# Routed experts of an attention and mixture-of-experts layer: blocks of 128 rows become pairs of half blocks of 64 rows, with the weights as the stationary operand

**Profile.** One profiled execution on the slowest core, in us unless ns is written; L12 is line 12 of the kernel. 1 busy time (PEld: TensorE's weight loads), 2 busy tenths in 40 slices (PEclk: granted clock), 3 DMA queues, 4 the chain that ended last, 5 costly groups with the idle time before them and its releaser, 6 DMA issues.

```text
span 814.8 us, 11226 instructions
## 1 busy us (share of the span) xinstructions
PE 747.8 (92%) x3771; PEld 620.0 (76%) x3771; DVE 596.4 (73%) x1019; ACT 296.9 (36%) x865; POOL 303.2 (37%) x279
## 2 busy tenths in 40 slices
PE   2889999999999999999999999999998969999970
PEld 2767887888788878878887887888776758777750
DVE  6979887886888698778869887886888586333335
ACT  2633434342543334344424434442444341222210
POOL 3554234322523343253316235322422423565530
PEclk9989999999999999999999999999999998999995
DMA  9211021002102010210011011001047405445528
GB/s 351 83 47 53 1 78 34 19 1 78 51 0 77 0 51 0 77 51 0 24 53 51 0 77 46 5 0 42 1 172 305 170 5 193 142 159 163 166 96 309
DMA packets 22723, 65.90 MB, mean 81 GB/s; under 512 B 5491, under 2 KB 5619, under 8 KB 20262
## 3 DMA queue, kind: packets, MB, share of 16 engines
q1 hardware_dynamic: 17734, 49.27, 16.6%
q0 software_dynamic: 4960, 16.26, 6.3%
HBM read 53.19 MB, written 12.32 MB: 80 GB/s over the span
## 4 chain that ended last, share of the span: by engine, by line
PE 70%; DVE 21%; ACT 3%; issue 3%; DMA 2%; POOL 1%; DVEq 0%; SPq 0%; POOLq 0%; ACTq 0%
PE bank_ps L562 16%; PE bank_ps L564 16%; PE bank_ps L563 16%; PE bank_ps L820 7%; PE bank_ps L666 4%; PE bank_ps L839 3%; PE bank_ps L674 3%; ACT sb_probs L957 2%; DVE sb_probs L1317 2%; DVE sb_rope_b L1288 2%; DVE sb_rope_b L1287 2%; DVE sb_rope_a L1286 2%; DVE sb_capped L1296 2%; PE bank_ps L805 2%; DVE sb_neg_max L1301 1%
## 5 line engine op out<-in xcount | busy, mean ns | idle before, releaser
L957 ACT ACTIVATE sb_probs<-sb_capped,sb_neg_max 128x128 f32<-128x128 f32 x256 | 99.8, 391 | 92.8 <-DVE sb_neg_max L1301 92.7
L1104 POOL TENSOR_TENSOR sb_q_t<-sb_rope_a,sb_rope_b 128x512 f32<-128x512 f32 x64 | 82.4, 1287 | 121.5 <-DVE sb_rope_b L1288 121.5
L562 PE MATMUL bank_ps<-sb_act_hi,sb_wq_lo 128*128 128x512 f32 x256 | 104.6, 409 | 4.2 <-DVE sb_rope_b L1288 4.2
L562 PE MATMUL bank_ps<-sb_wo_hi,sb_o_lo 128*128 128x512 f32 x256 | 101.6, 397 | 2.3 <-DVE sb_o_lo L1329 2.2
L564 PE MATMUL bank_ps<-sb_act_hi,sb_wq_hi 128*128 128x512 f32 x256 | 100.8, 394 | 0.0
L563 PE MATMUL bank_ps<-sb_act_lo,sb_wq_hi 128*128 128x512 f32 x256 | 100.4, 392 | 0.0
L564 PE MATMUL bank_ps<-sb_wo_hi,sb_o_hi 128*128 128x512 f32 x256 | 99.9, 390 | 0.0
L563 PE MATMUL bank_ps<-sb_wo_lo,sb_o_hi 128*128 128x512 f32 x256 | 99.8, 390 | 0.0
L965 ACT CAST sb_o_hi<-bank_ps 128x512 fp32r<-128x512 f32 x64 | 37.5, 586 | 116.7 <-PE bank_ps L564 116.7
L1071 POOL TENSOR_TENSOR sb_wq_lo<-sb_wq_raw,sb_wq_hi 128x512 fp32r<-128x512 f32 x32 | 41.3, 1291 | 101.9 <-ACT sb_wq_hi L888 101.9
L950 ACT CAST sb_probs_hi<-bank_ps 128x512 fp32r<-128x512 f32 x64 | 37.6, 587 | 98.1 <-PE bank_ps L674 98.1
(11 more groups left out here) (233 smaller groups left out, 1583.3 us busy)
## 6 DMA issues: line engine op xcount, KB each, us to landing
sb_wq_raw<-wq SPq DMA_DIRECT2D x8, 1024.0 KB, 4.8
sb_wo_raw<-wo SPq DMA_DIRECT2D x8, 1024.0 KB, 4.7
sb_res<-w SPq DMA_DIRECT2D x16, 512.0 KB, 6.6
sb_wkv_raw<-wkv SPq DMA_DIRECT2D x8, 512.0 KB, 5.6
sb_res<-w SPq DMA_DIRECT2D x16, 256.0 KB, 7.2
sb_gather_y<-y_scratch SPq DMA_DIRECT2D x16, 256.0 KB, 5.5
sb_acc<-x SPq DMA_DIRECT2D x2, 1024.0 KB, 8.9
rows_scratch<-sb_q_t SPq DMA_DIRECT2D x8, 256.0 KB, 4.2
```

Source lines behind the costliest of these rows:

```text
L562: pe.matmul(out_ap, st_lo, mv_hi, start=first, stop=False)
L957: ins = nc.scalar.activation(probs[:, s % 2, j, :], capped[:, s % 2, j, :], ACT.Exp, bias=neg_max[:, s % 2, j:j + 1], scale=1.0, accum_out ...
L1104: nc.gpsimd.tensor_tensor(dst, rope_a[:, part, :], rope_b[:, part, :], ALU.add).then_inc(roped, 1)
```

**Starting point.**

- time, median of 3: 816.53 us
- the profiled execution's own time: 816.7 us
- its span in the profile: 814.8 us
- mean granted TensorE clock: 0.976
- busy, TensorE products: 747.8 us (92%)
- busy, TensorE weight loads: 620.0 us (76%)
- busy, VectorE: 596.4 us (73%)
- busy, ScalarE: 296.9 us (36%)
- busy, GpSimd: 303.2 us (37%)
- 700 to 780 us: TensorE busy in every 20 us: 20.00 us
- 700 to 720 us: VectorE, ScalarE, GpSimd busy: 7.08, 5.17, 11.95 us
- 800 to 814.8 us: TensorE, VectorE busy: 0.00, 10.04 us

**Reference program.**

```python
x = x + xattn(layernorm(x), ctx, ...)          # 32 heads, rope, mask
xt = layernorm(x).reshape(1024, 512)
gate = ...                                     # [1024, 16], two entries in a row are not zero
def step(y, p):                                # once for each of the 16 experts
    w1, b1, w2, b2, w3, b3, ge = p             # w1, w2: 512 x 128; w3: 128 x 512
    h = silu(xt @ w1 + b1) * (xt @ w2 + b2)
    return y + ge[:, None] * (h @ w3 + b3)
x = x + y + shared(xt)
```

**Modification.** An expert's rows are rounded up to 64 instead of 128, so there are (2032 // 64 + 16 + 1) // 2 = 24 pairs of half blocks, and the two halves of a pair may belong to different experts. The inner products take the weights as stationary operand and stream the 64 rows of a half, so that `h` comes out transposed already; its biases are now added per partition by ScalarE and VectorE. The weights of a pair are copied from `res` to `half_w` (ScalarE for the first half, VectorE for the second, and VectorE copies w3 of the second half). The outer product is four products of 256 columns, the two halves with 64 stationary columns each, written to partitions 0 to 63 and 64 to 127. Gather, transposes of the rows, copy out of PSUM and scatter stay per 128 rows.

```diff
-NB = (TOP * T - NE) // P + NE
+HB = P // 2
+NB = ((TOP * T - NE) // HB + NE + 1) // 2
+HALVES = 2 * NB
...
-            def routed_inner(i, e):
+            def routed_bias():
+
+                pe.wait_ge(b12_split, 1)
+                pe.wait_ge(experts_ready, 1)
+                for a in range(2):
+                    ins = pe.matmul(bank[7][:, a * HALVES:(a + 1) * HALVES], b12[:, a * P:(a + 1) * P],
+                                    expert_hot[:, :], start=True, stop=True)
+                ins.then_inc(bias_found, 1)
+
+            def routed_inner(i):
 
                 pe.wait_ge(rt_copied, i + 1)
-                if i == 0:
-                    pe.wait_ge(res_loaded, NE * 32)
                 if i < 2:
                     pe.wait_ge(y_added, B - 1 + i)
                 if i >= 2:
-                    pe.wait_ge(rt_h, i - 1)
-                dst = bank[2 + i % 2][:, 0:2 * P]
-                w = res[:, bass.ds(e, 1), 0:2 * C * P].rearrange("p o (a c n) -> p (o a) c n", a=2, c=C)
-                for c in range(C):
-                    pe.matmul(dst.rearrange("p (a n) -> p a n", a=2), turned_x[:, i % 2, c, :], w[:, :, c, :],
-                              start=c == 0, stop=False)
-                pe.matmul(dst, expert_hot[:, i:i + 1].to_broadcast([P, P]), b12[:, :], start=False,
-                          stop=True).then_inc(rt_inner, 1)
-
-            def routed_turn_h(i):
-
-                pe.wait_ge(rt_h, i + 1)
-                if i >= 2:
-                    pe.wait_ge(rt_ht_copied, i - 1)
-                pe.transpose(bank[4 + i % 2][:, 0:P], routed_h[:, i % 2, :], ident[:, :]).then_inc(rt_ht, 1)
+                    pe.wait_ge(rt_ht, i - 1)
+                dst = bank[2 + i % 2][:, 0:2 * P].rearrange("p (a x n) -> p a x n", a=2, x=2)
+                for x in range(2):
+                    pe.wait_ge(w_copied[x], i + 1)
+                    for a in range(2):
+                        for c in range(C):
+                            ins = pe.matmul(dst[:, a, x, :], half_w[i % 2][x][:, a, c, :],
+                                            turned_x[:, i % 2, c, x * HB:(x + 1) * HB], start=c == 0, stop=c == C - 1)
+                ins.then_inc(rt_inner, 1)
 
             def routed_out(i, e):
 
-                pe.wait_ge(rt_ht_copied, i + 1)
+                pe.wait_ge(rt_ht, i + 1)
+                pe.wait_ge(w3_copied, i + 1)
...
-                pe.matmul(bank[6 + i % 2][:, :], routed_ht[:, i % 2, :],
-                          res[:, bass.ds(e, 1), 2 * C * P:2 * C * P + E].rearrange("p o n -> p (o n)"),
-                          start=True, stop=True).then_inc(rt_out, 1)
+                own = res[:, bass.ds(e, 1), 2 * C * P:RES].rearrange("p o n -> p (o n)")
+                for x in range(2):
+                    cols = slice(x * HALF // 2, (x + 1) * HALF // 2)
+                    pe.matmul(bank[6 + i % 2][0:HB, cols], routed_ht[:, i % 2, 0:HB], own[:, cols], start=True, stop=True)
+                    ins = pe.matmul(bank[6 + i % 2][HB:P, cols], routed_ht[:, i % 2, HB:P], half_w3[i % 2][:, cols],
+                                    start=True, stop=True)
+                ins.then_inc(rt_out, 1)
...
             for i in range(NB):
-                e = pe.value_load(expert_i[0:1, i:i + 1], min_val=0, max_val=NE - 1)
+                e = pe.value_load(expert_i[0:1, 2 * i:2 * i + 1], min_val=0, max_val=NE - 1)
                 if i + 1 < NB:
                     routed_turn(i + 1)
-                if i > 0:
-                    routed_turn_h(i - 1)
-                routed_inner(i, e)
+                routed_inner(i)
                 if i > 0:
                     routed_out(i - 1, held)
...
+            def routed_weights(i):
+
+                if i == 0:
+                    act.wait_ge(experts_ready, 1)
+                    act.wait_ge(res_loaded, NE * 32)
...
+                e = act.value_load(expert_i[0:1, 2 * i:2 * i + 1], min_val=0, max_val=NE - 1)
+                if i >= 2:
+                    act.wait_ge(rt_inner, i - 1)
+                nc.scalar.copy(half_w[i % 2][0][:, :, :, :].rearrange("p a c n -> p (a c n)"),
+                               res[:, bass.ds(e, 1), 0:2 * C * P].rearrange("p o n -> p (o n)")).then_inc(w_copied[0], 1)
...
+            held = routed_weights(0)
             for i in range(NB):
-                if i > 0:
-                    routed_ht_copy(i - 1)
-                dve.wait_ge(rt_silu, i + 1)
-                nc.vector.tensor_tensor(routed_h[:, i % 2, :], bank[2 + i % 2][:, P:2 * P], routed_silu[:, i % 2, :],
-                                        ALU.mult).then_inc(rt_h, 1)
+                e = routed_weights(i + 1) if i + 1 < NB else None
+                routed_w3(i, held)
+                held = e
+                routed_gated(i)
                 if i > 0:
                     routed_y_copy(i - 1)
```

More of the change, by code:

```diff
@@ L44 @@
 TOP = 2
-NB = (TOP * T - NE) // P + NE
-CONSTS = 15
-BLOCKS_MAX = 32
+HB = P // 2
+NB = ((TOP * T - NE) // HB + NE + 1) // 2
+HALVES = 2 * NB
+CONSTS = 14
+BLOCKS_MAX = NB
 RG = 4
@@ L199, in build @@
         routed_silu = at(36 * KB, "routed_silu", [P, 2, P])
-        routed_h = at(37 * KB, "routed_h", [P, 2, P])
-        routed_ht = at(38 * KB, "routed_ht", [P, 2, P])
+        routed_ht = at(37 * KB, "routed_ht", [P, 2, P])
+        half_w = [[at((first + 4 * x) * KB, f"half_w{i}{x}", [P, 2, C, P]) for x in range(2)] for i, first in enumerate((38, 52))]
+        half_w3 = [at((first + 8) * KB, f"half_w3{i}", [P, E]) for i, first in enumerate((38, 52))]
+        ended = at(56 * KB, "ended", [P, HALVES, NE])
         gates_t = [at((48 + 2 * h) * KB, f"gates_t{h}", [BLOCKS, HALF], F32R) for h in range(2)]
@@ L230, in build @@
         sums_e = later("sums_e", [P, NE, NE])
-        over_e = r3[:, :, :].rearrange("p b e -> p (b e)").rearrange("p (e b) -> p e b", b=B)
+        over_e = sums_e
         blocks_e = later("blocks_e", [P, NE])
@@ L236, in build @@
         earlier = later("earlier", [P, RG, RG])
-        tile_starts = later("tile_starts", [P, B])
-        block_starts = later("block_starts", [P, BLOCKS_MAX])
-        block_no = later("block_no", [P, BLOCKS_MAX])
+        half_starts = later("half_starts", [P, T // HB])
+        half_no = later("half_no", [P, HALVES])
         tile_no = later("tile_no", [P, TOP, B])
@@ L245, in build @@
         rank_gate = later("rank_gate", [P, TOP * B])
-        expert_f = later("expert_f", [P, BLOCKS_MAX])
-        expert_i = later("expert_i", [P, BLOCKS_MAX], I32)
+        expert_f = later("expert_f", [P, HALVES])
+        expert_i = later("expert_i", [P, HALVES], I32)
         token_p = later("token_p", [P, BLOCKS_MAX])
@@ L252, in build @@
         token_i = later("token_i", [P, BLOCKS_MAX], I32)
-        expert_hot = later("expert_hot", [P, BLOCKS_MAX], F32R)
+        expert_hot = later("expert_hot", [P, HALVES], F32R)
         b12 = later("b12", [P, 2 * P], F32R)
+        block_bias = later("block_bias", [P, 2, HALVES])
         b3_split = later("b3_split", [P, E], F32R)
@@ L401, in build @@
         rt_silu = sem("rt_silu")
-        rt_h = sem("rt_h")
         rt_ht = sem("rt_ht")
-        rt_ht_copied = sem("rt_ht_copied")
+        bias_found = sem("bias_found")
+        bias_ready = sem("bias_ready")
+        w_copied = [sem(f"w_copied{x}") for x in range(2)]
+        w3_copied = sem("w3_copied")
         rt_out = sem("rt_out")
@@ L845, in _ @@
                 shared_out(b)
-            pe.wait_ge(experts_ready, 1)
+                if b == B - 2:
+                    routed_bias()
             held = None
             for i in range(NB):
-                e = pe.value_load(expert_i[0:1, i:i + 1], min_val=0, max_val=NE - 1)
+                e = pe.value_load(expert_i[0:1, 2 * i:2 * i + 1], min_val=0, max_val=NE - 1)
                 if i + 1 < NB:
                     routed_turn(i + 1)
-                if i > 0:
-                    routed_turn_h(i - 1)
-                routed_inner(i, e)
+                routed_inner(i)
                 if i > 0:
@@ L857, in _ @@
                 held = e
-            routed_turn_h(NB - 1)
             routed_out(NB - 1, held)
@@ L1057, in routed_copy @@
                 nc.scalar.copy(turned_x[:, i % 2, :, :], bank[i % 2][:, :].rearrange("p (c t) -> p c t", c=C)).then_inc(rt_copied, 1)
+            def routed_weights(i):
+                if i == 0:
+                    act.wait_ge(experts_ready, 1)
+                    act.wait_ge(res_loaded, NE * 32)
+                    act.wait_ge(h2_ready, 4)
+                    act.wait_ge(tokens_found, 1)
+                e = act.value_load(expert_i[0:1, 2 * i:2 * i + 1], min_val=0, max_val=NE - 1)
[3 more added lines that the diff above has]
+                               res[:, bass.ds(e, 1), 0:2 * C * P].rearrange("p o n -> p (o n)")).then_inc(w_copied[0], 1)
             routed_copy(0)
+            routed_weights(0)
+            act.wait_ge(bias_found, 1)
```

(72 more changed lines are left out.)

**Forecast.** TensorE was taken to bound the routed stage: 24 pairs of 5.1 us, 122 us, replace 31 blocks' 100.8 us; with about 2 us at the start, 24 us are added, giving 841 us, 8 times in 10 between 815 and 860.

**After the run.** Change in run time: +2.6%.

The kernel with pairs of half blocks takes 838.38 us (median of 4 runs, 837.59 to 855.46), the kernel before 816.58 us; the ratio is 1.0259 with a 95% interval of 1.0245 to 1.0274. It is slower by 21.8 us. (The run of 855.46 us was a disturbed one and is not in the ratio.) The profiled execution of after has a span of 835.8 us, that of before 814.8 us.

The account below looks back on a forecast made before the run.

Parts of the forecast that it names:

- this mechanism: Inner product: the weight load, not the 64-column stream, holds each pass; 32 passes at 0.108 us, 3.46 us a pair.
- The row that it took the rate from: Scores' f32 products with fresh 128x128 weights, 128 columns: shortest spacing found, 0.111 us, taken as held by the load.
- 5.1 us for a pair: Routed stage on TensorE: transposes 0.44, inner product 3.46 and outer product 1.2 us; 24 pairs take 122 us.
- The outer product was forecast at 1.2 us: Outer product of a pair: 1.73 us serial, 0.86 side by side; 1.2 us taken, partly overlapped, tile change included.
- The row transposes were left at 0.44 us: Start of each pair on TensorE: the four transposes take 0.44 us, as in a block before.
- The start: Ahead of the first product, which now waits for copies: about 2 us more.
- What was hidden: Routed stage: VectorE's work, some 3.3 us a pair by 0.69 us per 512 elements, stays hidden, as does ScalarE's.
- The tail behind the last copy out of PSUM: End of the kernel, behind the last block: unchanged.
- The other side: Faster, chance 0.14: streaming-rate passes (0.054 us), overlapped outer halves; pair 3.03 us, or about 3.4 VectorE-bound; kernel about 798 us.

**Why the prediction held, and where its terms were off.**

**The main cause: weight loads.** The kernel became 21.8 us slower because each pass of its inner product now lasts as long as the load of its 128 weight columns, 0.110 us, although it streams only 64 columns. The 32 passes of a pair take 3.52 us where the 8 passes of a block, with 256 columns each, took 1.73 us. The prediction had this mechanism: it said that a pass of 64 columns would not run at its streaming rate, 0.054 us, but at that of its weight load, and put 0.108 us, 3.46 us a pair. Its ground for it was weaker than its outcome. The row that it took the rate from, f32 products of the attention at 0.111 us, has 128 columns to stream, which by 0.216 us for 256 take 0.108 us themselves; so that row cannot tell the load from the stream, and that the load would hold was an assumption that came out right, with some luck. That it does is shown by runs: with each product loading 64 instead of 128 weight columns, and half of the inner width so left out, the kernel went from 838.4 to 800.5 us; with twice the columns streamed behind each load it stayed at 839.3 us; and with the rows as stationary operand again, pairs and copies kept, it took 810.9 us. The Trainium skill, "TensorE: Matmul & The Clock Gate", section "LDWEIGHTS (loading the stationary operand)", gives a load as its columns divided by 1.2, in ns, an estimate of 107 ns for 128 columns and 53 ns for 64. The trace agrees for the first with 110 ns from pass to pass, and shows 61 ns for the second, where the load was not separated from the stream.

**The number of blocks.** Going from 31 blocks to 24 pairs is worth a little by itself: with the rows as stationary operand again and the pairs kept, the kernel took 810.9 us, 0.7% under the kernel before. It is no more, since a pair took 3.87 us there and a block 3.25 us. In the changed kernel it was the price of a pair, 5.12 us against 3.25 us for a block, that ate it: 24 x 5.12 = 122.9 us against 31 x 3.25 = 100.8 us. The prediction had 5.1 us for a pair.

**Two terms inside the pair were off, in opposite directions.** The outer product was forecast at 1.2 us, as partly overlapped halves with the tile change included; its halves overlap fully, 0.21 us for two passes of 256 columns side by side, and it took 1.02 us with the change of tile. The row transposes were left at 0.44 us; they take 0.59 us, where the array changes back to full tiles ahead of them. A change of tile costs some 0.15 us each way, 0.30 us a pair, 7 us in all. No run changed the tiles alone, but the 0.15 us go where the change goes: with the rows as stationary operand in tiles of 64 columns, they moved away from the outer product (0.87 us) to the bias products, the first ones behind the transposes (0.58 us where two passes side by side are 0.43 us). The first weight load behind a change starts with its product (745.24 and 745.25 us), and not 0.42 us ahead of it as in the kernel before. The Trainium skill, "TensorEngine Tiling (Array Packing)", section "Key Properties", says that a change of tiling mode drains the engine. The trace agrees, with these 0.15 us and the load that is not ahead. The two misses, -0.18 and +0.15 us a pair, nearly cancel by luck, so the total is closer than its terms.

**The start.** About 2 us were forecast for the copies ahead of the first product. TensorE waited 1.0 us there for ScalarE's copy, which had itself waited for the DMA that brings the experts' weights; the first inner product started at 690.38 us instead of 689.15. The term was sized 0.8 us too large.

**What was hidden stayed hidden.** VectorE was forecast at 3.3 us a pair, by 0.69 us for 512 elements as its copy out of PSUM shows. Its copy from SBUF to SBUF takes 0.70 us for 1024 elements, so it is busy only 8.29 us in 20, about 2.1 us a pair. The term was too large, and on no path. The tail behind the last copy out of PSUM, forecast unchanged, is 23.0 us instead of 23.5.

**The other side.** The prediction's way to a faster kernel had two conditions: short passes at the streaming rate, and halves of the outer product that overlap. The second came true and the first did not. Its figure of about 798 us took VectorE as the bound at 3.4 us a pair; VectorE needs 2.1 us, so that bound does not exist here. The kernel with half the stationary columns comes near that figure, with 800.5 us, for another reason: TensorE stays busy all through and takes 3.46 us a pair, in passes of 0.061 us and with the tile changes.

**What to carry to other kernels.**

Before operands are swapped, compare for each pass the columns that it loads with the columns that it streams: with fresh weights of 128 f32 columns each pass costs 0.11 us here, whether it streams 64 columns or 128, so streaming fewer than 128 rows behind such loads saves nothing, and the order to take is the one that loads few columns and streams many. Put small products into halves of the array side by side, which gave the full factor of two here, and group work of the same tile size, since each change of tile went with 0.15 us. When a change has two parts, price them apart: the rounding to 64 rows, with its copies and half tiles, gained 0.7%, and the swap of operands that came with it lost 3.4%. And before a rate is taken from a row, see what else in that row would give the same rate.

**What the runs showed of the hardware that was not expected.**

- Two products in different column halves of the array start within 0.01 us of each other and cost together what one costs, 0.21 us for 256 f32 columns; in the kernel with the rows stationary this holds for 16 passes in a row (1.73 us).
- Streaming 128 instead of 64 columns behind a load of 128 is free to 0.002 us a pass.
- Behind a change between tiles of 128 and of 64 columns the first weight load starts with its product (0.01 us ahead or less) and not 0.42 us ahead, and the change comes with 0.15 us.
- In the changed kernel VectorE copies 128 x 1024 f32 within SBUF in 0.70 us, as long as 128 x 512 out of PSUM (0.69 us); ScalarE takes 1.05 us for the same copy.
- GpSimd's gathers became longer, from 988 ns on average to 1365 ns, where VectorE's copies within SBUF start with them; with the rows as stationary operand, where the same copies start 0.6 us behind the gathers, they take 975 ns (from 680 us on). They are on no path here, and the cause stays open.
